# Fewer blocks, full-row unread matmuls, and ScalarE for the key parts of three tiles in a four-stage hybrid layer

## The edit

The blocks that cleared semaphores are gone; the clearing moves to SyncE's start in a later stage. The first projection ends with eight unread float32 matmuls of 128 rows. In the first attention the unread matmuls of 48 rows in the lead and at its ends become float32 matmuls of 128 rows (`fill`). In the second projection ScalarE makes the high part of the keys of tiles 1, 3 and 5 from the normalised keys in SBUF; VectorE made all of them from PSUM. In the feed-forward, `gates()` moves ahead of the wait for the mixer, and the last two up matmuls of the second half come after the first two steps of `down`, not the second and fourth.

```diff
+A_UNREAD = 8
@@ project_a, tensor
+            for _ in range(A_UNREAD):
+                m.matmul(psT[:, 512:1024], t["identf"][:], xnT[:, 0:512], start=True, stop=True)
+def restart(sp, *sems):
...
+    for start, end in zip(starts, ends):
+        sp.sem_clear(range(start, end))
@@ ffn, tensor
                 expert_gates()
+                gates()
                 pe.wait_ge(s["mix_ready"], 1)
                 mix(0, 0)
-                gates()
                 mix(0, 1)
...
                         down(0, i)
-                        if i % 2:
-                            up(1, 2 + i // 2)
+                        if i < 2:
+                            up(1, 2 + i)
@@ ffn, sync
                 if project:
+                    restart(sp, t["sems_p"], t["sems_a"])
@@ attend_a, tensor
-    SPARE = 6
-    SPARE_FROM = 5
-    SPARE_EACH = 2
+    FILL = 384
+            def fill(out, cols, count=1):
+                for _ in range(count):
+                    mm.matmul(out[:, 0:cols], t["identf"][:], near[:].rearrange("p t e -> p (t e)")[:, 0:cols],
+                              start=True, stop=True)
             pe.wait_ge(consts, 16 * A_CONSTS)
+            fill(psS[2], 512, 2)
             for u in range(LEAD):
                 free_for(u)
                 max_score(u, 0)
                 max_score(u, 1).then_inc(use_ready, 1)
                 if u == FIRST_TURN:
                     turn_max(0)
-                if u >= SPARE_FROM:
-                    keep_busy(psS[2][:], 1, SPARE_EACH)
-            keep_busy(psS[2][:], 1, SPARE)
+                fill(psS[2], FILL)
...
                 elif g < LAG and g > 0:
-                    keep_busy(psO[:], 0, SPARE_EACH)
+                    fill(psO, 256)
...
-            keep_busy(psS[0][:], 0, 4)
+            fill(psS[0], 512)
             turn_out(NPAIR - 1)
-            keep_busy(psS[0][:], 0, 8)
+            fill(psS[0], 512, 2)
+KEYS_BY_SCALAR = (1, 3, 5)
@@ project_b, sync, first half
+            restart(sp, t["sems_f"])
@@ project_b, scalar
+                if k in KEYS_BY_SCALAR:
+                    act.wait_ge(s["k_normed"], k + 1)
+                    act.wait_ge(s["k_hi"], k)
+                    if k >= 2:
+                        act.wait_ge(s["ka_turned"], k - 1)
+                    a.activation(kp[:, k % 2, :, 0, :], kn[:, k % 2], ACT.Copy).then_inc(s["k_hi"], 1)
                 act.wait_ge(s["q_scaled"], k + 1)
@@ project_b, vector
-            dve.wait_ge(s["k_normed"], i + 1)
-            if i >= 2:
-                dve.wait_ge(s["ka_turned"], i - 1)
-            scaled_rows(kp[:, i % 2, :, 0, :], i, 1, "k_hi")
+            if i not in KEYS_BY_SCALAR:
+                dve.wait_ge(s["k_normed"], i + 1)
+                if i - 1 in KEYS_BY_SCALAR:
+                    dve.wait_ge(s["k_hi"], i)
+                if i >= 2:
+                    dve.wait_ge(s["ka_turned"], i - 1)
+                scaled_rows(kp[:, i % 2, :, 0, :], i, 1, "k_hi")
@@ hybrid_layer
                     project_a(nc, t, d)
-                    restart(nc, t["sems_p"])
                 attend_a(nc, t, d)
-                restart(nc, t["sems_a"])
...
                 ffn(nc, t, d, None, "f1", True)
-            restart(nc, t["sems_f"])
```

More of the change, by code:

```diff
@@ L280, in _ @@
              .then_inc(s["null_summed"], 1)
+            for _ in range(A_UNREAD):
+                m.matmul(psT[:, 512:1024], t["identf"][:], xnT[:, 0:512], start=True, stop=True)
+def restart(sp, *sems):
+    numbers = sorted(s.num for group in sems for s in group.values())
+    starts = [n for n in numbers if n - 1 not in numbers]
+    ends = [n + 1 for n in numbers if n + 1 not in numbers]
+    for start, end in zip(starts, ends):
+        sp.sem_clear(range(start, end))
 class Steps:
@@ L2023, in _ @@
         out.add(dve, 1)
[L2026 to L2036, removed]
 def attention_b(nc, t, d):
```

## The computation

```python
x = x + attn_a(layernorm(x))      # 16 heads of 8, L = 1024, bias log(exp(-|pos_i - pos_j|) + 1e-8)
x = x + ffn(layernorm(x))         # 8 experts mixed into one pair of weights:
#   g = mean_s(relu(x @ gw1.T + gb1) @ gw2.T + gb2); mW1 = W1 + sum_e g_e TW1_e; mW2, mb1, mb2 alike
#   out = gelu(x @ mW1.T + mb1) @ mW2.T + mb2
x = x + attn_b(layernorm(x))      # 16 heads of 64, causal, ALiBi, two null keys
#   q = l2norm(q) * q_scale; k = l2norm(k) * k_scale; softmax(8 q k^T + bias) v @ Wout
x = x + ffn(layernorm(x))         # the same weights again
```

## Where the time went without the edit

| | us |
|---|---|
| timed, median of 3 | 601.59 (591.78 to 602.84) |
| profiled execution, own time | 597.62 |
| its span, slowest core (3) | 595.8, mean granted clock 0.904 |
| core 2 | 595.7, 0.904 |
| the six other cores | 587.6 to 589.7, 0.948 |
| TensorE busy on core 3 | 547.1 (92%) |
| VectorE, ScalarE, GpSimd busy | 440.9, 415.5, 279.5 |

### One profiled run, no edit

How to read it: one execution, slowest core, us unless ns; L and a number is a source line. 1 busy time by engine, 2 the same in 40 slices (tenths; PEclk the granted TensorE clock), 3 DMA queues, 4 the chain that set the end, 5 groups by cost and what they waited for, 6 DMA issues and landing times. The chain is left out here.

```text
span 595.8 us, 16580 instructions; the slowest of 8 cores (587.6 to 595.8 us)
## 1 busy us (share of the span) xinstructions
PE 547.1 (92%) x6585; PEld 348.0 (58%) x6585; DVE 440.9 (74%) x787; ACT 415.5 (70%) x821; POOL 279.5 (47%) x387
## 2 busy tenths in 40 slices
PE   4299999999999998999889999999979999999987
PEld 2133233333333345574447889998438788989864
DVE  4696999999998014259886888885997689987361
ACT  3506988998899813447664777888778298899742
POOL 5124556755674420108634555553773265666230
PEclk9655999999999989998786888888899799999999
DMA  4420201111201057013350000000245000000430
GB/s 122 141 52 23 59 21 53 54 53 43 64 3 43 3 147 277 2 32 66 93 133 21 3 3 3 3 4 7 59 100 131 20 4 4 3 4 4 152 133 18
DMA packets 30300, 32.16 MB, mean 54 GB/s; under 512 B 7309, under 2 KB 24983, under 8 KB 29599
## 3 DMA queue, kind: packets, MB, share of 16 engines
q1 hardware_dynamic: 30057, 30.91, 18.5%
q10 hardware_dynamic: 168, 0.20, 0.1%
HBM read 21.73 MB, written 1.84 MB: 40 GB/s over the span
## 5 line engine op out<-in xcount | busy, mean ns | idle before, releaser
L979 ACT ACTIVATE aa_prob<-aa_psS 128x512 f32<-128x512 f32 x256 | 139.0, 596 | 26.7 <-PE aa_psS L1072 23.9
L993 DVE TENSOR_REDUCE aa_mx<-aa_psM 128x2 f32<-128x1024 f32 x128 | 148.9, 1219 | 9.7 <-PE aa_psM L1080 9.1
L1837 ACT ACTIVATE tb_hi<-b_psS 128x512 f16<-128x512 f32 x144 | 87.1, 605 | 37.2 <-PE b_psS L1731 31.8
L1889 POOL TENSOR_TENSOR tb_lo<-tb_full,tb_hi 128x512 f16<-128x512 f32 x64 | 73.9, 1157 | 78.3 <-ACT tb_full L1837 77.9
L1380 DVE TENSOR_REDUCE tb_nm<-b_psM 128x1 f32<-128x512 f32 (+7 forms) x128 | 92.6, 753 | 16.0 <-PE b_psM L1357 13.7
L1730 PE MATMUL b_psS<-tb_qa,tb_ka 128*128 128x128 f16 x576 | 93.5, 230 | 1.4 <-DMA tb_qb<-tb_turned 0.4
L1731 PE MATMUL b_psS<-tb_qb,tb_kb 94*128 94x128 f16 x576 | 93.6, 231 | 0.0
L1080 PE MATMUL aa_psM<-aa_k,aa_q 48*128 48x512 bf16 x256 | 82.4, 420 | 11.6 <-DMA aa_k<-parts 9.1
L1072 PE MATMUL aa_psS<-aa_q,aa_k 51*128 51x512 bf16 x256 | 83.7, 396 | 4.3 <-ACT aa_prob L979 3.6
L1837 ACT ACTIVATE tb_full<-b_psS 128x512 f32<-128x512 f32 x144 | 87.0, 604 | 0.0
L1765 PE MATMUL b_psO<-tb_v,tb_hi 128*128 128x65 f16 x576 | 70.0, 199 | 0.9 <-POOL tb_lo L1889 0.9
(11 more groups left out here) (263 smaller groups left out, 1100.8 us busy)
## 6 DMA issues: line engine op xcount, KB each, us to landing
tw<-in_tw_dram SPq DMA_DIRECT2D x2, 2048.0 KB, 12.7
perm<-in_perm_dram SPq DMA_DIRECT2D x8, 256.0 KB, 3.0
tb_kb<-tb_ka SPq DMA_DIRECT2D x8, 256.0 KB, 3.8
tb_ka<-tb_ka SPq DMA_DIRECT2D x8, 256.0 KB, 3.7
tb_qa<-in_tw_dram SPq DMA_DIRECT2D x1, 2048.0 KB, 9.9
tb_ka<-in_tw_dram SPq DMA_DIRECT2D x1, 2048.0 KB, 15.0
parts<-pa_parts SPq DMA_DIRECT2D x3, 512.0 KB, 3.0
tb_qb<-tb_qa SPq DMA_DIRECT2D x6, 256.0 KB, 3.1
```

Source lines behind the costliest of these rows:

```text
L979: nc.scalar.activation(prob[:, g % RING, h, :], psS[n % 3][:], ACT.Exp).then_inc(exp_done, 1)
L993: v.tensor_reduce(mx[:, part, :, tile], buffer_of(("max", u))[:].rearrange("p (h q) -> p h q", h=2), AX.X, ALU.max, negate=True).then_inc( ...
L1837: a.activation(to[:, r, :], psS[(par + u) % 2][:], ACT.Exp).then_inc(s["exp_done"], 1)
L1889: p.tensor_tensor(lo[:, r, :], full[:, r, :], hi[:, r, :], ALU.subtract).then_inc(s["lo_pool"], 1)
```

## On the chip

Faster: a run takes 2.3% less time than it did.

The changed kernel takes 577.75 us (median of 6 runs, 577.04 to 589.71) against 601.48 us before (591.23 to 602.84). The ratio is 0.9765, with a 95% interval of 0.9744 to 0.9786: 13.9 us faster. The medians lie further apart than the ratio says, since in most runs of the kernel before some cores ran at a lower clock over the second attention, as cores 2 and 3 do in the profile of before; the ratio, and the times given for the experiments, leave such runs out.

What follows compares the result with a forecast made beforehand. Largest was the first attention's start at a low TensorE clock: 6 us, plus blocks 0.9, keys 2.4, feed-forwards 0.7, 10 us on the path that sets the end. From median 591.6 us, from lowest 581.8 us; expected 588 us, 579 to 597 us.

Steps and rivals of the forecast that it cites:

- TensorE's clock at the first attention: First attention's start: 128-row unread matmuls keep TensorE at full clock instead of 1.2 GHz; 6 us together.
- That rows are what counts: First attention: the clock, low under busy 48-row matmuls and full under 128-row value matmuls, wants full-row work.
- split between lead and loop: First attention: first exponential about 3 us sooner, and the 10 us from it to the clock's recovery shrink by 3 us.
- The keys: Second projection: six tiles' high part off VectorE, 0.69 us each, at most 4.1 us; GpSimd and ScalarE take some back, 2.4 us.
- The blocks: Gaps between stages: three removed semaphore-clearing blocks give 0.3 us each, 0.9 us in all.
- the feed-forwards: Each feed-forward: gates ahead of the mixing fill the 0.46 us wait for the mixer; with moved up matmuls 0.7 us.
- The point of 588 us: Whole kernel: expected time, between 591.6 us from the median before and 581.8 us from the lowest time.

## Looking back

### Why the prediction was right about the direction and too small

The forecast was 588 us, in a range of 579 to 597 us; the kernel takes 577.75 us, 1.25 us below the range; that it would be faster by over 2% had a chance of 0.48. It summed the change to 10 us; the stages of the core that gained most sum to 15.5 us, of which 13.9 us arrive in the time.

**The main cause is TensorE's clock at the first attention, as forecast, and in its sum of 6 us rightly sized.** With the unread matmuls put back as they were, 48 rows and none at the end of the first projection, and nothing else changed, the lead (the 14 tiles of maxima ahead of the loop) and the loop together took 5.5 to 7.1 us more on each core; in the time that run lost 3.9 us (581.67 us), as its cores escaped some of the losses told further below. The clock fell to 0.50, the 1.2 GHz level, after TensorE's idle stretch, and stayed there while TensorE was busy all of 10 us. That rows are what counts was a reading of one place of one trace; two runs bear it out. Three unread bfloat16 matmuls of 48 rows after each tile, for about the same TensorE time, let the clock fall from 1.00 to 0.50 at 34 us on core 6, with TensorE busy 1.8 us or more of each 2 us; three of 128 rows, of the same type and columns, held it at 1.00 throughout. Their operands were another matrix too, an identity, and 48 rows of that were not run. The Trainium skill, "TensorE: Matmul & The Clock Gate", section "Part 1: The HAM clock gate", says that the clock is set by how busy TensorE has lately been. By that rule the first run would have kept its clock; the measurement decides here, and these matmuls of 48 rows did not hold the clock as those of 128 rows did.

**Its split between lead and loop was off.** The forecast gave each 3 us. The lead gained 1.7 to 2.3 us: the two unread matmuls ahead of the first tile delay VectorE's first maximum, which starts 2.4 us after ScalarE's table load, where it started 1.3 to 1.9 us after it. The maxima then come some 1.16 us apart on core 6, with VectorE and TensorE both busy all the time. The loop gained 3.6 to 4.7 us. With the shorter 128-row bfloat16 matmuls in it (0.82 us for three, where one float32 matmul takes 0.91 us) the lead took another 0.6 us less.

**A whole term was missing: the feed-forward's start, 1.7 us on seven of the eight cores.** The first attention ended in 48-row matmuls too, and a gap followed. On core 6 the clock was 0.66 in the 5 us around the feed-forward's start, and turning the attention's output took 8.02 us. It takes 6.33 us with 128-row matmuls there and the clock at 1.00. With 48 rows back and the gap kept short, four of eight cores had the dip; with the block back and 128 rows kept, none had it. Full rows were thus enough by themselves; that the shorter gap spares some cores (seven had the dip before) rests on one profile each. The sign stood in the page before: the row of the clock has an 8 in the slice around 215 us.

**The keys were mis-sized: 2.4 us forecast, 5.9 us measured on core 6 and 4.2 to 5.1 us on cores 0, 1, 4, 5 and 7.** The forecast took the 0.69 us of VectorE's high part for six tiles, and then let GpSimd and ScalarE take part of it back. They took nothing back. GpSimd was not behind: its low part starts 2.03 us after the tile's normalisation began, where it started 2.09 us after it, and ScalarE has its idle stretch just there. Each of the six following tiles comes 0.72 us sooner on every core, 4.3 us. That this is VectorE's share alone shows where neither kernel's clock fell: with the keys back on VectorE six cores took 31.16 to 31.18 us for the second half's tiles at a clock of 1.00, and core 6 of the changed kernel takes 29.02 us, 2.2 us less for three tiles.

The rest is the clock. In the first half TensorE's wait for VectorE's copy of the turned keys fell from 2.38 us to 1.58 us, and the clock, which had fallen behind that wait, stayed at 1.00: 0.7 us on every core. With the keys back on VectorE the wait was 2.38 us again, the clock 0.79 in that stretch, the tile there 0.8 to 1.3 us later, and the kernel took 582.4 to 583.5 us, 1.0% more. In the second half the clock gave core 6 another 0.9 us, cores 0, 5 and 7 nothing, and took 0.7 to 0.8 us from cores 1 and 4, where a dip at the half's start came in place of the one at tile 5.

**The blocks were sized rightly, the feed-forwards too low.** The blocks were forecast at 0.9 us; putting all three back cost 1.1 us, 0.33 to 0.42 us each. The feed-forwards were forecast at 0.7 us for both and gained 1.6 us: 0.6 us in the second, where of their two edits only the moved gates act, and 0.96 us in the first. The forecast priced the wait of 0.46 us ahead of the mixing, which the gates now fill. What they gave is their old place: they stood between the two halves of the first mixing, which took 2.57 us and takes 1.97 us without them. That leaves 0.36 us of the first feed-forward's gain for the moved up matmuls; the two edits were not run apart.

**Some of the gain is given back.** At the start of the second projection's second half the clock falls on seven of the eight cores, 0.66 in 5 us on core 0 where core 6 reads 1.00, and costs 1.7 us; before, three of the six cores that read 0.81 nowhere had that, and with the 48-row unread matmuls put back three of eight. The clock also falls in the first 20 us of the second attention, before and after. On four of eight cores it stays down longer now, a mean of 0.74 on core 0, where it was 0.83 on that core before, which costs 1.5 us. Why those cores and not the others is not settled: TensorE waits 1.86 us ahead of that second half on core 0 and on core 6 alike.

**The point of 588 us stood between two starting times.** The 10 us were taken from the lowest time before, which gives 581.8 us, and from the median, which gives 591.6 us; cores 2 and 3 of the profile of before read 0.81 over the second attention. Even the lower of the two is 4 us above what was measured, as the gain is 13.9 us. The ratio times the median before, 601.5 us, gives 587.4 us; that this lies next to 588 us is luck, a gain 4 us too small against a start 3.6 us below the median. Whether the change has a part in how often a core reads 0.81 was not tested.

### What to carry to other kernels

Read the clock's row of a profile for each stage before pricing a change there: each stretch under 1.00 that follows a wait of TensorE or matmuls of few rows is a price that an engine's busy time doesn't show, and here three such stretches (the first attention's start, the feed-forward's start, the second projection) together made up 7 to 9 us of a core's gain. Read it on several cores: the one whose stages were added up here gained 1.6 us or more beyond the five others compared. If TensorE must be kept at its full clock over a gap, fill it with unread matmuls that use all 128 rows; here cheap ones of 48 rows kept it busy but did not keep its clock. When work is moved off an engine that bounds a loop, count the whole operation as gained, if the engine that takes it stands idle just there, and look for who waited for the first engine.

### What the runs showed of the hardware

The clock has a further level here, 0.81, apart from 1.2 and 2.4 GHz. With 128-row bfloat16 unread matmuls in the lead, and with the blocks put back, all eight cores read it over the second attention, with TensorE busy all the time, as core 6 of the first of these two (first fence). In the kernel before, cores 2 and 3 read it (core 3 in the second fence):

```profile
320.00:400.00 80.00, 79.86 (x1435) 73.39 (x1432) 62.73 (x120) 66.53 (x144) 43.41 (x64) 0.81 0.01 3
```

```profile
320.00:400.00 80.00, 79.88 (x1370) 71.88 (x1369) 65.85 (x124) 64.31 (x140) 44.41 (x68) 0.81 0.01 3
```

The Trainium skill, "TensorE: Matmul & The Clock Gate", section "Part 1: The HAM clock gate", tells of a limiter of 13/16 of the clock that acts on a whole die of four cores under dense matmuls. The size agrees, 0.8125 beside 0.81; but in the profile of the kernel before only two cores of one die had it, cores 2 and 3, at a mean of 0.904 over their span, while cores 0 and 1 of that die had 0.948 (core 0 reads 0.99 over the same 80 us).

The operations that do not wait for TensorE kept their times at either level: one maximum of VectorE takes 1219 ns on average before and 1217 ns after, one exponential of ScalarE 596 and 597 ns.
